# Routing rows to per-expert regions inside the first attention, with the first tile's expert fixed

**Profile.** The page is one execution under the profiler, slowest core; times in us unless marked ns, Lnnn a source line. Parts: engine busy times, 40 slices in busy tenths (PEclk is TensorE's granted clock), DMA queues, the critical chain, the costliest instruction groups (busy, mean ns, idle before and its releaser), DMA issues.

```text
span 1834.1 us, 30494 instructions
## 1 busy us (share of the span) xinstructions
PE 1615.2 (88%) x9090; PEld 1146.1 (62%) x9090; DVE 970.7 (53%) x3073; ACT 627.5 (34%) x1780; POOL 311.0 (17%) x424
## 2 busy tenths in 40 slices
PE   5899899729999999999999899799998998777886
PEld 2555555519999866666666567477775446665554
DVE  4788787522222244444444435555555666765753
ACT  3555455303333233333333233133331014443322
POOL 4545554230000120000000001100000121212000
PEclk9999999859999989999999999899998999997787
DMA  4000006158999510000000000100000011300001
GB/s 107 15 15 15 15 21 189 57 185 276 321 319 328 177 40 13 13 6 12 12 12 6 1 7 18 32 23 21 18 19 15 18 31 36 102 27 1 1 1 36
DMA packets 88417, 117.36 MB, mean 64 GB/s; under 512 B 16428, under 2 KB 80140, under 8 KB 83212
## 3 DMA queue, kind: packets, MB, share of 16 engines
q1 hardware_dynamic: 85228, 113.05, 19.5%
q0 software_dynamic: 2048, 3.29, 0.6%
q10 hardware_dynamic: 1056, 0.01, 0.0%
HBM read 104.51 MB, written 8.52 MB: 62 GB/s over the span
## 4 chain that ended last, share of the span: by engine, by line
PE 70%; issue 12%; DVE 7%; ACT 4%; POOL 3%; DMA 2%; POOLq 0%; DVEq 0%; ACTq 0%; SPq 0%
PE bank L2183 14%; PE bank L2296 7%; PE bank L2476 7%; PE bank L2568 5%; PE bank L2269 5%; PE bank L2242 5%; PE bank L2280 4%; PE bank L2490 3%; PE bank L2326 3%; PE bank L2522 3%; PE bank L2234 3%; PE bank L2538 2%; PE bank L2655 2%; DVE work L1471 1%; ACT work L1005 1%
## 5 line engine op out<-in xcount | busy, mean ns | idle before, releaser
L1005 ACT ACTIVATE work<-bank,work 100x361 f32<-100x361 f32 (+1 forms) x272 | 158.9, 591 | 255.9 <-DVE work L1471 233.5
L2296 PEld LDWEIGHTS bank<-work 128*100 128x100 f32 x1760 | 183.4, 170 | 58.1 <-issue 29.5
L1480 DVE COPY work<-bank 128x300 f32<-128x300 f32 (+1 forms) x272 | 123.0, 489 | 172.0 <-PE bank L2280 171.5
L2296 PE MATMUL bank<-work 128*100 128x64 f32 (+1 forms) x1760 | 187.5, 257 | 13.8 <-DVE work L1480 13.7
L2476 PE MATMUL bank<-work 128*128 128x128 f32 x1280 | 153.0, 278 | 1.5 <-DMA work<-in_F_b1c 1.0
L2476 PEld LDWEIGHTS bank<-work 128*128 128x128 f32 x1280 | 150.4, 195 | 3.7 <-ACT work L1132 1.8
L1795 DVE SCALAR_TENSOR_TENSOR work<-bank,work 128x128 f32<-128x128 f32 x160 | 56.1, 351 | 181.3 <-PE bank L2476 168.6
L1471 DVE TENSOR_REDUCE work<-bank 100x1 f32<-100x361 f32 x208 | 101.9, 528 | 77.1 <-PE bank L2269 65.8
L2269 PE MATMUL bank<-work 64*100 64x361 f32 (+1 forms) x512 | 119.6, 544 | 1.1 <-ACT work L990 0.6
L765 POOL TENSOR_TENSOR work<-work,neg_half 100x1 f32<-100x1 f32 x96 | 53.1, 553 | 371.9 <-DVE work L1427 370.2
L2280 PE MATMUL bank<-ident,work 100*128 100x100 f32 x880 | 103.4, 252 | 8.9 <-ACT work L1005 8.1
(11 more groups left out here) (295 smaller groups left out, 2811.1 us busy)
## 6 DMA issues: line engine op xcount, KB each, us to landing
work<-in_F_w SPq DMA_DIRECT2D x60, 1024.0 KB, 6.4
work<-in_ctxT SPq DMA_DIRECT2D x64, 135.4 KB, 2.1
work<-in_ctx SPq DMA_DIRECT2D x32, 192.0 KB, 2.4
sorted_x<-zeros SPq DMA_DIRECT2D x1, 2560.0 KB, 11.1
work<-in_F_b SPq DMA_DIRECT2D x20, 128.0 KB, 6.7
work<-sorted_x SPq DMA_DIRECT2D x20, 128.0 KB, 3.6
sorted_y<-work SPq DMA_DIRECT2D x20, 128.0 KB, 6.3
work<-in_ctx SPq DMA_DIRECT2D x32, 78.8 KB, 2.3
```

The source lines that it names most:

```text
L1005: nc.scalar.activation(pr[:, 0:NK], S_bank[k][0:T, 0:NK], ACT.Exp, bias=nmax[k][0:T, :], accum_out=rsum[j][0:T, h:h + 1]).then_inc(s.exped ...
L1480: nc.vector.tensor_copy(PT[k][:, 0:CH, :], PT_bank[k][:, 0:CH * T].rearrange("p (c t) -> p c t", c=CH)).then_inc(s.probs_copied.sem, 1)
L2296: ins = nc.tensor.matmul(to, PT[k][:, c, :], values, start=(c == 0), stop=(c == CH - 1))
```

**Timings so far.**

| what | value |
|---|---|
| median of 3 runs | 1841.81 us (1841.78 to 1844.24) |
| the profiled execution: its own time | 1835.95 us |
| the profiled execution: span of the trace | 1834.1 us |
| PE busy over the span | 1615.2 us (88%) |
| DVE, ACT, POOL busy | 970.7 (53%), 627.5 (34%), 311.0 (17%) us |
| 92 to 300 us (first attention): PE, DVE, ACT, POOL busy | 186.95, 169.51, 108.56, 107.42 of 208 us |
| the same stretch: share of the DMA engines | 0.10 |
| 300 to 400 us: PE busy, granted clock | 58.96 of 100 us, 0.76 |
| 440 to 480 us (mixture): PE busy, share of the DMA engines | 40.00 of 40 us, 0.97 |

**Task.**

```python
x = x + tanh(g_xattn[0]) * L0_xattn(ctx, layernorm(x), mask, ...)   # normed context, 4 heads, keys and queries RMS-normed
x = x + tanh(g_ffn[0])   * L0_ffn(layernorm(x), ...)

def L0_ffn(x, router_w, router_b, w1, b1, w2, b2):                  # 8 experts, hidden 1024
    top1 = argmax(softmax(x @ router_w + router_b))                 # one expert for each row
    for i in range(8):
        a, g = split(x @ w1[i] + b1[i], 2)                          # 256 -> 2 x 1024
        y = (a * sigmoid(g)) @ w2[i] + b2[i]
        out = out + where(top1 == i, y, 0)
```

**Change tried.** The regions: expert e owns rows e x 1664 onward in `sorted_x` and `sorted_y`, which grow from 2,560 to 14,208 rows of 1 KB. So a row's place is known as soon as its batch is counted: its rank in the batch plus the running count of its expert. Rank, place and scatter of batch t are done inside the attention, two to three batches later, from a ring of four buffers. Only the last batch is left for the mixture. Every expert has at least one tile, so tile 0 is always expert 0's; its first-layer weights are fetched during the attention into the space of the third mixture's weights, which are now fetched at the start of the second attention. Both buffers are filled with zeros at the start of the first attention, by six transfers that ScalarE starts. Apart from that, the first transfers are put in another order, and X is stored in eight parts, each as soon as its two batches are final.

```diff
+TILES_EACH = STEPS0                       # 13
+ZERO_PARTS = 3
+ROOM0 = TILES_EACH * P                    # 1664
+ROWS0 = (E0 - 1) * ROOM0 + TILES0 * P     # 14208
+RING = 4
-FRONT = ("gains", "wkv", "wlkv")
+FRONT = ("gains", "head_gains", "wkv", "wlkv")
-        sorted_x = nc.dram_tensor("sorted_x", (TILES0 * P, D), F32, kind="Internal").ap()
+        sorted_x = nc.dram_tensor("sorted_x", (ROWS0, D), F32, kind="Internal").ap()
         ...
 # SyncE, start: the first context goes first, X before the weights
+                load_x(start.x_loaded, 0, 2)
                 load_weights("wkv")
-                load_x(start.x_loaded, 0, 2)
         ...
 # SyncE, end of the first attention
-                sp.wait_ge(start.zeros, 2)
-                sp.dma_start(sorted_x.rearrange("(i p) d -> p i d", p=P),
-                             zeros[:, :].rearrange("p (o d) -> p o d", o=1).broadcast_to([P, TILES0, D])).then_inc(mx0.zeroed, 16)
+                for c in range(2):
+                    sp.dma_start(w1_first[:, c, :], a["F0_w1"][0:1, c * P:(c + 1) * P, :].rearrange("o p n -> p (o n)")
+                                 ).then_inc(mx0.w1_in0, 16)
         ...
 # SyncE, mixture
-                tile0, tile1 = expert_of(0), expert_of(1)
-                first_layer(tile0, 0)
-                first_layer(tile1, 1)
-                second_layer(tile0, 0)
-                sp.wait_ge(s.scattered, 16 * B)
-                rows(0, 0)
+                second_layer(bass.ds(0, 1), 0)
+                sp.wait_ge(start.zeros, 4 + 16 * ZERO_PARTS)
+                sp.wait_ge(s.scattered, 16 * B)
+                sp.dma_start(TR[0][:, :], sorted_x[0:P, :]).then_inc(s.rows_in0, 16)
+                sp.wait_ge(s.places, PLACED)
+                tile1 = expert_of(1)
                 rows(1, 1)
+                first_layer(tile1, 1)
         ...
 # SyncE, last phase
+                for u in range(B // 2):
+                    sp.wait_ge(mx3.resid, u + 1)
+                    sp.dma_start(out[2 * u:2 * u + 2, :, :].rearrange("b t d -> t b d"), X[0:T, 2 * u:2 * u + 2, :]
+                                 ).then_inc(stored, 16)
-            sp.dma_start(out.rearrange("b t d -> t b d"), X[0:T, :, :]).then_inc(stored, 16)
         ...
 # GpSimd: the scatter of one batch, called for batch t-3 in step t of the first attention
+            def scatter(t, slot):
+                if isinstance(t, int) and t == 0:
+                    pool.wait_ge(mx0.zeroed, 16 * ZERO_PARTS)
+                if not (isinstance(t, int) and t > B - RING):
+                    wait_count(pool, mx0.scattered, 16 * t)
+                wait_count(pool, mx0.ln_x, 3 * (t + 1))
+                wait_count(pool, mx0.places, 1 + 5 * t + 4)
+                apart(pool)
+                nc.gpsimd.indirect_dma_start(sorted_x, bass.IndirectOffsetOnAxis(PQ[slot][0:T, 0:1], 0), XR0[0:T, slot, :],
+                                             None).then_inc(mx0.scattered, 16)
         ...
-                for t in range(B):
-                    nc.gpsimd.indirect_dma_start(sorted_x, bass.IndirectOffsetOnAxis(PI[0:T, t:t + 1], 0), XR0[0:T, t, :],
-                                                 None).then_inc(s.scattered, 16)
+                for t in range(B - 3, B):
+                    scatter(t, t % RING)
         ...
 # ScalarE, first attention, after the projections of batches 0 and 1 and ahead of the loop over batches
+                    act.wait_ge(start.zeros, 4)
+                    part = ROWS0 // P // ZERO_PARTS
+                    for rows, done in ((sorted_x, mx0.zeroed), (sorted_y, start.zeros)):
+                        for n in range(ZERO_PARTS):
+                            act.dma_start(rows[n * part * P:(n + 1) * part * P, :].rearrange("(i p) d -> p i d", p=P),
+                                          zeros[:, :].rearrange("p (o d) -> p o d", o=1).broadcast_to([P, part, D])
+                                          ).then_inc(done, 16)
+                    act.wait_ge(start.gates, 16)
+                    nc.scalar.activation(gates[:, :], gates[:, :], ACT.Tanh).then_inc(start.scaled, 1)
                     three_deep(act, first_attend, finish)
         ...
 # VectorE, each batch of the first attention (the copy router_keep is gone)
+            def place_rank(t, k, counted):
+                nc.vector.tensor_tensor(RANK[0:T, :], counted[0:T, RANKS_AT:RANKS_AT + E0], BASE[k][0:T, :], ALU.add
+                                        ).then_inc(mx0.places, 1)
+                nc.vector.tensor_tensor(BASE[1 - k][:, :], counted[:, COUNTS_AT:COUNTS_AT + E0], BASE[k][:, :], ALU.add
+                                        ).then_inc(mx0.places, 1)
         ...
+            def place_sum(t):
+                nc.vector.tensor_tensor_reduce(out=RANK[0:T, :], in0=RANK[0:T, :], in1=OH1[0:T, :], scale=1.0, scalar=0.0,
+                                               op0=ALU.mult, op1=ALU.add, accum_out=PF1[0:T, :]).then_inc(mx0.places, 1)
         ...
 # TensorE, each batch of the first attention
+            def router_ranks(t, counted):
+                wait_count(pe, mx0.route, 5 * (t + 1))
+                nc.tensor.matmul(counted[0:T, RANKS_AT:RANKS_AT + E0], earlier[0:T, 0, :], OH1[0:T, :], start=True, stop=True)
+                return nc.tensor.matmul(counted[:, COUNTS_AT:COUNTS_AT + E0], ones[0:T, :], OH1[0:T, :], start=True, stop=True)
```

More of the change, by code:

```diff
@@ L52 @@
 AHEAD = (0, 1, 5, 2, 6, 8, 3, 4, 9, 10, 7)
-ALONE = tuple(n for n in AHEAD if n < 8)
+ALONE = (0, 1, 5, 6, 2, 3, 4, 7)
 BY_STEP = {5: 0, 6: 1, 3: 4, 4: 3, 7: 2}
@@ L56 @@
 PHASES = 8
-PLACED = 29
-WORK = 26800
-ROUTER_AT, LOGITS_AT = 256, 456
+ZERO_PARTS = 3
+ROOM0 = TILES_EACH * P
+ROWS0 = (E0 - 1) * ROOM0 + TILES0 * P
+RING = 4
+PLACED = 1 + 5 * B + 19
+WORK = 26860
+ROUTER_AT, LOGITS_AT, RANKS_AT, COUNTS_AT = 256, 456, 464, 472
 TURN_AT = 256
@@ L303, in flamingo_kernel @@
         x_bias = {0: column("gains", "L0_ln_l_b", 2), 3: column(6, "L3_ln1_b", 2)}
-        q_gain = column("gains", "L0_qn_g2")
-        k_gain = column("gains", "L0_kn_g2")
+        q_gain = column("head_gains", "L0_qn_g2")
+        k_gain = column("head_gains", "L0_kn_g2")
         bq3, bv3 = column(6, "L3_bq", 2), column(6, "L3_bv", 2)
@@ L322, in flamingo_kernel @@
         lin2 = sb("F2_weight", [P, 2, E2, D])
+        w1_first = lin2[:, :, :, :].rearrange("p c e n -> p c (e n)")
         for c in range(2):
-            loads.append((5, lin2[:, c, :, :], a["F2_weight"][:, c * P:(c + 1) * P, :].rearrange("e p n -> p e n")))
-        start = signals(nc, ctx, "start", "x_loaded rest_loaded consts gates gates_done neg_half scaled zeros")
-        loaded = {p: ctx.enter_context(nc.semaphore(f"weights_loaded_{p}")) for p in (*FRONT, *range(1, 7))}
+            loads.append(("linear", lin2[:, c, :, :], a["F2_weight"][:, c * P:(c + 1) * P, :].rearrange("e p n -> p e n")))
+        start = signals(nc, ctx, "start", "x_loaded rest_loaded consts gates neg_half scaled zeros")
+        loaded = {p: ctx.enter_context(nc.semaphore(f"weights_loaded_{p}")) for p in (*FRONT, *range(1, 7), "linear")}
         n_loads = {p: 0 for p in loaded}
@@ L340, in flamingo_kernel @@
         mx0 = signals(nc, ctx, "routed", "ln_x rstd_x x_turned x_copied logits route "
-                      "xr_copied ranks places zeroed scattered rows_in0 rows_in1 w1_in0 w1_in1 w2_in0 w2_in1 rows_turned rows_copied value gate sigmoid hidden out "
+                      "ranks places zeroed scattered rows_in0 rows_in1 w1_in0 w1_in1 w2_in0 w2_in1 rows_turned rows_copied value gate sigmoid hidden out "
                       "y_copied y_stored0 y_stored1 gathered0 gathered1 gathered2 gathered3 resid")
@@ L396, in flamingo_kernel @@
         area = Area()
-        TXI = area.take(TILES0, dt=I32)
-        PI = area.take(B, dt=I32)
+        TXI, OFFI = area.take(TILES0, dt=I32), area.take(TILES0, dt=I32)
         assert area.at <= ct_at
-        OH = area.take(B, E0)
-        CUM = [area.take(B, E0) for _ in range(2)]
-        PLACE = area.take(B, E0)
+        CNT = area.take(E0)
         GT = area.take(E0, STEPS0)
         NT = [area.take(E0) for _ in range(4)]
-        TE = area.take(TILES0, E0)
+        TE, SHIFT = area.take(TILES0, E0), area.take(TILES0, E0 - 1)
+        SKIP = area.take(E0)
         TX = [area.take(TILES0) for _ in range(2)]
-        PF = area.take(B)
+        OFF = [area.take(TILES0) for _ in range(2)]
         assert area.at <= ct_end
@@ L425, in flamingo_kernel @@
         Rst6, Rmv, Rrs = area.take(6), area.take(2), area.take(1)
-        LG0, V80, I80, I1 = area.take(E0), area.take(8), area.take(8, dt=U32), area.take(B)
-        RX = KT[0][:, 4 * P * PAIRS[0]:4 * P * PAIRS[0] + D]
+        LG0, V80, I80, I1 = area.take(E0), area.take(8), area.take(8, dt=U32), area.take(1)
+        PI, PQ = area.take(B, dt=I32), [area.take(1, dt=I32) for _ in range(RING)]
+        OH1, BASE, RANK, PF1 = area.take(E0), [area.take(E0) for _ in range(2)], area.take(E0), area.take(1)
```

(153 more changed lines are left out.)

73 lines of the change are left out of this document (38 added, 35 removed).

**After the run.** The kernel now needs 2.0% more time.

| what (the last four rows: us from the start of the profiled execution's span) | before | after |
|---|---|---|
| median | 1841.8 us (4 runs, 1837.95 to 1844.24) | 1876.05 us (4 runs, 1874.35 to 1881.59) |
| ratio, 95% interval | | 1.0195 [1.0174, 1.0216] |
| span of the profiled execution | 1834.1 us | 1879.4 us |
| the X update of batch 0 (DVE) starts at | 74.62 | 142.34 |
| the X update of batch 15 starts at | 369.52 | 449.21 |

The kernel became slower by 1.95%. The interval excludes 1 but takes in 1.02, so a loss of 2% is neither shown nor excluded. The milestones are those of the profiled executions, whose spans lie 45.3 us apart, while the medians lie 34.2 apart.

A forecast was written before the change was run, and what follows sets the result against it. TensorE idling in three places and ScalarE held by its zero starts were taken to set the time: 1842 - 35 (savings) + 6 (loop) + 68 (stall and clock) = 1881 us; predicted 1878 us, range 1808 to 1900.

The forecast's parts named there:

- The stall: Ahead of the first attention's batch loop: zero starts hold ScalarE 65 us without a softmax; low clock adds 3 us.
- The likeliest way to the other side: Batch loop: ScalarE's queue takes all six starts at once, zeros flow beside the attention, 1813 us; faster had chance 0.33.
- The mixture's start: Before the mixture's first matmul: one batch and one scatter left, first matmul near 383 instead of 407.2, saving 24 us.
- The end: After the last X update: seven eighths of X stored earlier, 4 us expected in place of one store, saving 8.
- The kernel's start: Before the first matmul: X no longer queues behind weights, 3 us saved of 14.15.
- The loop: First attention's batches: each gains a 1.29 us scatter, small VectorE operations, two small matmuls; 6 us in all, at most 17.

**Why the prediction was right, and the two sizes that it missed.**

The kernel is slower because ScalarE itself starts the 29.1 MB of zeros, six transfers in a row ahead of the loop over the batches, and is held for 65.4 us, until 22.6 of the 24.2 MB of the first five are out; TensorE idles 66 us. With the same six transfers started one a batch the kernel took 1815.7 us in place of 1876.1; with the six starts alone added to the old kernel, that took 1907.4 us in place of 1841.7.

- **The stall.** The forecast was 65 us of ScalarE held, from a row in which the start behind a fill of 2.56 MB took 3.62 us and from a flow of 350 GB/s, and 3 us of low clock behind it, for which it named no row. Measured: 65.4 us held, and from the first matmul of scores (queries times keys) to the end of batch 0 it took 68.1 us more than before. The clock was low behind the gap, granted at 0.67 for 12.5 us, and the first four matmuls there took 3.75 us where they had taken 1.96. The rule behind it, that a start waits for the transfer ahead of it and the last start is free, was tested with two transfers of 14.55 MB in place of six of 4.85: ScalarE was held 38 us, and the time was 1850.5 us.
- **The likeliest way to the other side** was that ScalarE's queue takes all six starts at once, and the time would be 1813 us. It does not. With one start at the head of each of six batches, so that only the last one met a full queue, the time was 1815.7 us: 26 us below the old kernel, where the forecast without the stall had 29. The Trainium skill says in "DMA: Bandwidth & Descriptors", section "Issuing engines are not separate DMA queues", that transfers of all engines run on the same 16 DMA engines and interleave. The trace agrees: with the fill in two transfers, the attention's loads of 192 KB that SyncE started landed in 7.2 us (2.5 in the old kernel) while the second 14.55 MB flowed. The same section of the Trainium skill says that the time that a start takes on its engine is "usually small relative to the DMA itself". Here the starts in the row took 13.9 us each, as long as the transfers, and the measurement decides.
- **The mixture's start.** Of 16 scatters behind one another, one per 1.29 us, one was to be left, saving 24 us. Measured 24.6: 13.1 us from the last X update of the attention to the first matmul, where it was 37.7.
- **The end.** With X stored in eight parts the tail was to shrink from 12 us to 4. It shrank from 12.1 to 3.1.
- **The kernel's start: mis-sized.** Three microseconds were counted for X no longer queueing behind weights. TensorE was indeed 3.2 us ahead at 28.8 us, but then its clock was granted at 0.52 from 32 to 38 us, where the old kernel's trace has 1.00: two groups of four matmuls took 2.95 and 3.78 us in place of 1.95 and 1.98, and 0.4 us was left at the first scores. The new order is not needed for that: with the old order and only the six fills added, the clock in this stretch was 0.66.
- **The loop: mis-sized as well.** Six microseconds were counted for the scatter and the small operations; it was 12.0. The new work is some 4.4 of them: a steady batch takes 0.41 us more, and the two counting matmuls on TensorE's path take 0.40. No scatter, thought to be the risk, stands in the chain of waits between 266 and 316 us. Another 4.6 are the clock, at 0.50 for 10 us behind the jump back at the loop's end. The last 2.9 fell in the last three batches, the last two of which had a clock of 0.56 and 0.50 where the old kernel had 0.89 and 0.68.

The two misses have the same sign, 2.6 and 6 us, and both go with TensorE's clock, of which the prediction had only the 3 us behind the stall. That the median of 1876.05 us came within 2 us of the 1878 that were named is in part luck. The forecast's sum was 39 us (1881), and 1878 was named without a reason for the difference; the profiled executions lie 45.3 us apart and the medians 34.2. The old kernel's profiled execution, at 1835.95 us, was 5.9 us below its median, and the changed kernel's, at 1881.59, was 5.5 above. What is not shown is why the clock fell where it did. Behind the jump it fell in the changed kernel and in the one with the starts spread over six batches, and not in the one with two transfers, whose loop is that of the changed kernel.

**What to carry to other kernels.**

Price a transfer on a compute engine's queue by what is ahead of it on that queue: the start is free while the queue has room and afterwards costs the time of the bytes ahead. So large fills are spread so that each part is out before the next is started (1815.7 us in place of 1876.1), or put on an engine with nothing to do, which was not tried here; one long transfer as the last start costs less than several shorter ones. And ask of every buffer that a change enlarges what fills it: the early scatters saved 24.6 us, and the zeros of their regions, started in a row by ScalarE, held TensorE for 66.

**What the runs showed of the hardware.**

- A start behind a full queue holds the engine at the rate of the queue: three starts of 4.85 MB took 41.51 us, 350 GB/s. The first start was taken in 0.41 us whether it had 4.85 or 14.55 MB.
- A held start returned when all but 1.6 MB of the transfer ahead of it was out: 12.95 of 14.55 MB, 5.7 us before it landed.
- An attention with its own transfers of 0.3 MB a batch ran at its old pace beside the zeros, with 317 GB/s moved in all: 20.28 us from batch 0 to batch 1 with and without them. Its loads of 192 KB took 7.2 us to land in place of 2.5, but they had been started ahead.
- Behind a stall of some 3 us at the loop's jump the granted clock fell to 0.50 for 10 us in one kernel, which cost 4.6 us, more than the stall; in another with the same loop it stayed at 1.00. So such a stall can be followed by a low clock, and need not be.
